# Causal attention after a full softmax: maxima up to the diagonal, clamped sums behind it, key tiles in pairs

### What does this kernel compute?

```python
xn = _layernorm(x, axis=-1)
Q, K, V = ((xn @ W).reshape(b, n, HEADS, HEAD_DIM) for W in (Wq, Wk, Wv))
scores = einsum('bqhd,bkhd->bhqk', Q, K) / sqrt(HEAD_DIM)
alpha = softmax(scores, axis=-1)
alpha = where(tril(ones(n, n)), alpha, 0)
s = einsum('bhqk,bkhd->bqhd', alpha, V)
g = silu(ffn_fp4(xn))
x = x + s * g
```

### What was edited?

A scan now covers query tile q against key tiles 0 to q only, one bank at a time (40 scans of 136 tiles a head instead of 54 units of 256 tiles). What lies behind is scored a second time with the maximum's rows included: for query tiles 3 to 15 in the double-bank buffers that also hold the exponentials' scores, summed in place by ScalarE with a shift of -60; for query tiles 0 to 2 in scan banks, limited to 140 by VectorE into SBUF (`held`), then summed by ScalarE in one instruction each. The rescaling of per-bank sums (`lower`) is gone, the sum is limited to 1e12 and multiplied by exp(60). Key tiles p and 15-p form a pair: 17 tiles of scores in three instructions of 6, 6 and 5 tiles, applied together, with the diagonal products of a pair in different column groups. ScalarE's copies go to VectorE. PSUM is divided into three scan banks, two double banks for exponentials, one for the output. Waits in the loop compute their count from one multiply and one add (`InLoop`).

```diff
-        PROW = 4
-        TB = 2
-        SB = 5
+        SB = 3
+        PAIRS = QT // 2
+        PT = QT + 1
+        PBUF = BUFS
+        MBUF = 2
+        BEHIND_SHIFT = 60.0
+        BEHIND_MOST = 1e12
+        CLAMPED = 3
+        CEILING = BEHIND_SHIFT + 80.0
...
-        ps_scan = ctx.enter_context(nc.psum_tensor("ps_scan", [P, SB * BANK], F32))
-        ps_t = [ctx.enter_context(nc.psum_tensor(f"ps_t{n}", [P, BANK], F32)) for n in range(TB)]
+        ps_s = [ctx.enter_context(nc.psum_tensor(f"ps_s{n}", [P, BANK], F32)) for n in range(SB)]
+        ps_e = [ctx.enter_context(nc.psum_tensor(f"ps_e{n}", [P, 2 * BANK], F32)) for n in range(2)]
...
+        scans = []
+        for p in range(PAIRS):
+            for q in (p, QT - 1 - p):
+                scans += [(q, b * TPB, min(TPB, q + 1 - b * TPB)) for b in range(-(-(q + 1) // TPB))]
...
+        CUTS = ((0, 6), (6, 12), (12, PT))
+        exps = []
+        for p in range(PAIRS):
+            rows_of = [("row", p, a, b) for a, b in CUTS]
+            left = QT - 1 - p
+            half = p + 1 + -(-left // 2)
+            others = []
+            if p < CLAMPED:
+                pass
+            elif left > 8:
+                others += [("behind", p, p + 1, half, 0), ("behind", p, half, QT, 1)]
+            else:
+                others += [("behind", p, p + 1, QT, 0)]
+            if QT - 2 - p != p:
+                others += [("behind", QT - 2 - p, QT - 1 - p, QT, 0)]
+            for k in range(3):
+                exps += rows_of[k:k + 1] + others[k:k + 1]
...
+        clamps = [(q, a, min(TPB, QT - a)) for q in range(CLAMPED) for a in range(q + 1, QT, TPB)]
...
+        OFFSET, ROWS_AT, APPLY_AFTER, CLAMPS_AT, CLAMPS_EVERY = 8, 5, 5, 2, 12
...
+        for e in range(E):
+            u, back = (e - OFFSET, 1) if e >= OFFSET else (e - OFFSET + E, 2)
+            order.append(("exp", u, back))
...
+            order += [(what, n, back) for what, n in after.get(u, [])]
+            if back == 1:
+                order += [(what, n, 2) for what, n in after.get(u + E, [])]
+            while k < S and k * E <= e * S:
+                order.append(("scan", k, 0))
...
+            def clamp(head, c, back):
+
+                q, a, tiles = clamps[c]
+                wait(dve, clamp_scored, C * head + c + 1)
+                if a == q + 1:
+
+                    wait(dve, held_ready, CLAMPED * head + q)
+                dve.tensor_scalar(held[:, (a - q - 1) * P:(a - q - 1 + tiles) * P],
+                                  bank_of("clamp", c, back)[:, 0:tiles * P], CEILING, None, ALU.min).then_inc(clamped, 1)
...
+            def scan(i, n, k):
+                q, key, tiles = scans[k]
+                bank = take_bank(i, ("scan", k, 0))
+                pe.matmul(bank[:, 0:tiles * P], qT[n][0:PR, q * P:(q + 1) * P],
+                          kT[n][0:PR, key * P:(key + tiles) * P], start=True, stop=True).then_inc(scanned, 1)
...
+            def scores(head, m, u):
+
+                wait(pe, exp_ready, E * head + u - 1)
+                out = ps_e[u % 2]
...
+            def apply_pair(head, m, p):
+
+                wait(pe, exp_ready, E * head + exp_of(p, PT - 1) + 1)
...
+                for r, j in enumerate((p, QT - 1 - p)):
+                    for g in range(CG):
+                        first = next((q for q in range(j + 1, QT) if q % CG == g), None)
+                        if first is not None:
+                            at = diagonal_at(p, r) + first - j
+                            end = diagonal_at(p, r) + QT - j
+                            pe.matmul(ps_o[32 * g:32 * g + 32, (first // CG) * P:SLOTS * P], v[:, m, j, :],
+                                      probs_of(m, p)[:, at:end:CG, :], start=(p == 0 and r == 0), stop=False, skip_group_check=True)
+                wait(pe, mask_ready, 2 * PAIRS * head + 2 * p + 2)
+                for r, j in enumerate((p, QT - 1 - p)):
+                    at, g = slice((j // CG) * P, (j // CG + 1) * P), j % CG
+                    pe.matmul(ps_o[32 * g:32 * g + 32, at], v[:, m, j, :], masked[:, p % MBUF, r, 0, :],
+                              start=False, stop=True, skip_group_check=True)
+                    ins = pe.matmul(ps_o[32 * (g ^ 1):32 * (g ^ 1) + 32, at], ones_17[:], masked[:, p % MBUF, r, 1, :],
+                                    start=False, stop=True, skip_group_check=True)
...
+            def exponentials(head, n, u):
+                wait(act, scored, E * head + u + 1)
+                bank = ps_e[u % 2]
...
+                    act.activation(probs_of(n, p)[:, first:last, :].rearrange("p t q -> p (t q)"),
+                                   bank[:, 0:(last - first) * P], ACT.Exp).then_inc(exp_ready, 1)
...
+                    act.activation(both, both, ACT.Exp, bias=-BEHIND_SHIFT,
+                                   accum_out=behind[:, n, part, q:q + 1]).then_inc(exp_ready, 1)
+
+            def sum_held(head, n, q):
+                wait(act, clamped, C * head + last_clamp[q] + 1)
+                scores = held[:, 0:(QT - 1 - q) * P]
+                act.activation(scores, scores, ACT.Exp, bias=-BEHIND_SHIFT,
+                               accum_out=behind[:, n, 0, q:q + 1]).then_inc(held_ready, 1)
```

More of the change, by code:

```diff
@@ L717, in attention @@
         nrows = sb("nrows", [3 * QT, P], BF16)
[L718 to L722, removed]
+        behind = sb("behind", [P, BUFS, 2, QT], F32)
+        bsum = sb("bsum", [P, QT], F32)
+        held = sb("held", [P, (QT - 1) * P], F32)
+        den_behind = sb("den_behind", [P, QT], F32)
+        probs = sb("probs", [P, PBUF, PT, P], F32)
+        masked = sb("masked", [P, MBUF, 2, 2, P], F32)
         causal = sb("causal", [P, 2, P], F32)
@@ L754, in attention @@
[L754 to L773, removed]
@@ L795, in attention @@
[L795 to L812, removed]
@@ new lines, in attention, with exp_of @@
+        E = len(exps)
+        assert E % 2 == 0
+        def exp_of(p, at):
+            return next(u for u in range(E) if exps[u][0] == "row" and exps[u][1] == p and exps[u][2] <= at < exps[u][3])
+        clamps = [(q, a, min(TPB, QT - a)) for q in range(CLAMPED) for a in range(q + 1, QT, TPB)]
+        C = len(clamps)
+        last_clamp = [max(c for c in range(C) if clamps[c][0] == q) for q in range(CLAMPED)]
+        OFFSET, ROWS_AT, APPLY_AFTER, CLAMPS_AT, CLAMPS_EVERY = 8, 5, 5, 2, 12
@@ new lines, in attention @@
+        after = {}
+        for p in range(PAIRS):
+            after.setdefault(exp_of(p, PT - 1) + APPLY_AFTER, []).append(("apply", p))
+        done = exp_of(PAIRS - 1, PT - 1) + APPLY_AFTER
+        for what, k in (("copy", 1), ("turn", 3), ("result", 4), ("inverse", 7), ("gate", 8)):
+            after.setdefault(done + k, []).append((what, 0))
+        after.setdefault(E + 1, []).append(("bsum", 0))
+        for c, (q, a, _) in enumerate(clamps):
+            at = CLAMPS_AT + CLAMPS_EVERY * q + 2 * ((a - q - 1) // TPB)
+            after.setdefault(at, []).append(("clamp", c))
+            if c == last_clamp[q]:
+                after.setdefault(at + 2, []).append(("held", q))
@@ new lines, in attention @@
+        order = [("split", 0, 1)]
+        k = 0
+        for e in range(E):
+            u, back = (e - OFFSET, 1) if e >= OFFSET else (e - OFFSET + E, 2)
+            order.append(("exp", u, back))
+            if exps[u][0] == "row":
+                order += [("mask", 2 * exps[u][1] + r, back) for r in range(2)
+                          if exps[u][2] <= diagonal_at(exps[u][1], r) < exps[u][3]]
+            order += [(what, n, back) for what, n in after.get(u, [])]
[3 more added lines that the diff above has]
+                order.append(("scan", k, 0))
+                if k == ROWS_AT:
+                    order.append(("rows", 0, 1))
+                k += 1
@@ L853, in attention, with bank_of @@
+        names = [z[0] for z in order]
+        assert [names.count(z) for z in ("scan", "exp", "clamp", "held", "mask", "apply", "turn", "gate")] == \
+            [S, E, C, CLAMPED, 2 * PAIRS, PAIRS, 1, 1]
+        ring = [z for z in order if z[0] in ("scan", "clamp", "rows", "turn")]
+        assert len(ring) % SB == 0
+        def bank_of(what, k, back):
+            return ps_s[ring.index((what, k, back)) % SB]
         LOADS = 13
         loaded = [sem(f"loaded{n}") for n in range(BUFS)]
+        rows_set = [sem(f"rows_set{n}") for n in range(BUFS)]
@@ L857, in attention @@
         max_ready = sem("max_ready")
-        sum_ready = sem("sum_ready")
-        negall_ready = sem("negall_ready")
         split_step = sem("split_step")
[L861 to L865, removed]
+        rows_turned = sem("rows_turned")
+        rows_read = sem("rows_read")
+        scored = sem("scored")
+        exp_ready = sem("exp_ready")
+        clamp_scored = sem("clamp_scored")
+        clamped = sem("clamped")
+        held_ready = sem("held_ready")
         mask_ready = sem("mask_ready")
@@ L928, in rows @@
             def rows(i, n):
```

(81 more changed lines are left out.)

315 lines of the change are left out of this document (124 added, 191 removed).

### Where does the old version spend its time?

How to read it: one execution, slowest core, us unless ns; L and a number is a source line. 1 busy time by engine, 2 the same in 40 slices (tenths; PEclk the granted TensorE clock), 3 DMA queues, 4 the chain that set the end, 5 groups by cost and what they waited for, 6 DMA issues and landing times.

```text
span 3729.0 us, 83690 instructions
## 1 busy us (share of the span) xinstructions
PE 3314.9 (89%) x20964; PEld 1464.3 (39%) x20964; DVE 3302.5 (89%) x4879; ACT 2797.3 (75%) x7772; POOL 1764.3 (47%) x3454
## 2 busy tenths in 40 slices
PE   3988889898799999999999999999999999999997
PEld 2645556565233333333333333333333333333332
DVE  7549999999799999999999999999998999999993
ACT  1432222222599999999999999999999999999996
POOL 3337777777144444444444444444444444444444
PEclk9999999999699999999999999999999999999999
DMA  4760000000400010000111111111111111111110
GB/s 145 230 197 0 0 0 0 0 0 0 124 25 25 25 36 25 25 25 24 31 36 27 28 28 28 40 28 28 28 27 34 35 27 28 28 28 40 28 26 32
DMA packets 127824, 143.56 MB, mean 38 GB/s; under 512 B 22528, under 2 KB 106624, under 8 KB 127360
## 3 DMA queue, kind: packets, MB, share of 16 engines
q1 hardware_dynamic: 127360, 138.03, 13.1%
HBM read 86.84 MB, written 50.33 MB: 37 GB/s over the span
## 4 chain that ended last, share of the span: by engine, by line
ACT 24%; PE 23%; issue 17%; DVE 7%; ACTq 1%; POOL 1%; DVEq 0%; SPq 0%; DMA 0%; POOLq 0%
ACT ps_scan L1215 14%; ACT probs L1231 9%; PE ps_scan L1120 9%; PE ps_t L1144 7%; DVE negmax L1082 7%; PE ps_o L1165 6%; PE ps_o L1171 1%; ACTq L1213 1%; ACT lower L1250 0%; POOL masked L1013 0%; DVE r_sb L1089 0%; PE ps_o L1169 0%; ACTq L1227 0%; DVEq L1081 0%; ACT nrows L1222 0%
## 5 line engine op out<-in xcount | busy, mean ns | idle before, releaser
L1082 DVE TENSOR_REDUCE negmax<-ps_scan 128x1 f32<-128x512 f32 (+1 forms) x3456 | 2473.1, 781 | 206.8 <-PE ps_scan L1120 173.7
L1013 POOL TENSOR_TENSOR masked<-probs,causal 128x128 f32<-128x128 f32 x2048 | 879.5, 454 | 1370.2 <-ACT probs L1231 1339.1
L1120 PE MATMUL ps_scan<-kT,qT 96*128 96x512 bf16 x4096 | 1394.3, 394 | 121.3 <-issue 73.1
L1231 ACT ACTIVATE probs<-ps_t 128x512 f32<-128x512 f32 (+3 forms) x2560 | 1329.0, 562 | 154.6 <-PE ps_t L1144 152.6
L1215 ACT ACTIVATE ps_scan<-ps_scan,negmax 128x512 f32<-128x512 f32 (+3 forms) x2304 | 1397.4, 612 | 35.9 <-DVE negmax L1082 32.0
L1144 PE MATMUL ps_t<-qT,kT 99*128 99x512 bf16 (+3 forms) x2560 | 918.5, 360 | 92.9 <-ACT probs L1231 51.5
L1165 PE MATMUL ps_o<-probs,v 128*32 128x384 f32 (+2 forms) x6912 | 700.7, 420 | 0.0
L1120 PEld LDWEIGHTS ps_scan<-kT,qT 96*128 96x128 bf16 x4096 | 366.8, 99 | 535.4 <-ACT ps_scan L1215 254.0
L1215 ACT ACTIVATION_READ_ACCUMULATOR ps_scan<-ps_scan,negmax 128x1 f32 x2304 | 530.8, 230 | 0.0
L1144 PEld LDWEIGHTS ps_t<-qT,kT 99*128 99x128 bf16 x2560 | 246.9, 97 | 678.5 <-ACT probs L1231 482.9
L1169 PE MATMUL ps_o<-masked,v 128*32 128x128 f32 x2048 | 400.1, 277 | 1.1 <-POOL masked L1013 1.1
(11 more groups left out here) (129 smaller groups left out, 2725.6 us busy)
## 6 DMA issues: line engine op xcount, KB each, us to landing
qk_parts<-parts SPq DMA_DIRECT2D x96, 256.0 KB, 3.7
qT<-qk_parts SPq DMA_DIRECT2D x384, 64.0 KB, 2.6
kT<-qk_parts SPq DMA_DIRECT2D x384, 64.0 KB, 2.7
v_rows<-vout SPq DMA_DIRECT2D x16, 1024.0 KB, 5.1
v<-v_rows SPq DMA_DIRECT2D x64, 256.0 KB, 2.8
xg<-in_L_attn_content_dram SPq DMA_DIRECT2D x4, 2048.0 KB, 17.9
x_again<-in_L_attn_content_dram SPq DMA_DIRECT2D x4, 2048.0 KB, 16.2
out_dram<-xg SPq DMA_DIRECT2D x64, 128.0 KB, 2.2
```

The source lines that it names most:

```text
L1013: pool.tensor_tensor(masked[:, j % PROW, a, :], probs[:, j % PROW, j, :], causal[:, a], ALU.mult).then_inc(mask_ready, 1)
L1082: dve.tensor_reduce(negmax[:, n, b, q:q + 1], ps_scan[:, in_scan(k)], AX.X, ALU.max, negate=True).then_inc(max_ready, 1)
L1120: last = pe.matmul(ps_scan[:, at:at + BANK], qT[n][0:PR, q * P:(q + 1) * P], kT[n][0:PR, keys:keys + BANK], start=True, stop=True)
L1231: act.activation(probs[:, j % PROW, a:a + tiles, :].rearrange("p t q -> p (t q)"), ps_t[bank][:, 0:tiles * P], ACT.Exp).then_inc(turn_read, 1)
```

### What were the times without the change?

| what | value |
|---|---|
| median time | 3733.94 us |
| profiled execution, span | 3729.0 us |
| PE (matmul) busy, of the span | 3314.9 us, 89% |
| DVE busy | 3302.5 us, 89% |
| ACT busy | 2797.3 us, 75% |
| POOL busy | 1764.3 us, 47% |
| stretch 2200 to 2600 us (attention): PE, DVE, ACT, POOL busy | 369.49, 368.79, 374.38, 169.84 us of 400 |
| granted TensorE clock in that stretch | 0.98 of full |

### Faster or slower?

Change in run time: +10.7%.

The changed kernel takes 4136.01 us (4134.71 to 4139.9) where the kernel before took 3735.16 us beside it: ratio 1.1075, 95% interval 1.106 to 1.1091. It is 401 us slower, 6.3 us for each of the 64 heads; 3,490 us (3,370 to 3,640) had been predicted. The profiled execution has a span of 4138.1 us.

The account below looks back on a forecast made before the run. VectorE, ScalarE and TensorE bound attention, the slowest setting the gain; afterwards ScalarE at 33 us plus starving leaves 38.5 us a head, 3.8 less, 243 us over 64 heads. Predicted 3,490 us, range 3,370 to 3,640.

Parts of the forecast that it names:

- What limits the kernel before: Attention heads: VectorE, ScalarE and TensorE all over 90% busy, so the gain is what the slowest of the three gives up.
- VectorE and ScalarE's own work: Attention, per head: VectorE falls to 31 us, 9 less; ScalarE from 38.5 to 33 us, then the longest queue.
- TensorE's own work: Attention, per head: TensorE's sum stays near 36 us, a pair of key tiles fitting in about 1.4 us.
- the price of starving ScalarE: Attention, two score buffers: ScalarE runs short during pairs; eight pairs cost 4 to 7 us a head, small exponentials another 1.
- The other side: Attention: pairs as slow as two tiles, exponential handovers stalling ScalarE 0.15 us; 44 us a head, 3,840 us; slower 0.11.

### Why was the prediction wrong?

**The main cause.** The changed kernel is slower because ScalarE and TensorE wait for each other at two double-bank score buffers, and because TensorE's clock falls with these waits. ScalarE takes all its 256 tiles a head (but for 42 held ones) from the two buffers, and one being read leaves at most one ready. In the kernel before it had two chunk banks and five scan banks to draw on. Its idle time rose from 2.8 to 15.1 us a head (stretch 1500 to 3000 us), while its busy time fell only from 39.9 to 34.1: together 6.5 us more, and 6.3 us a head is what the kernel lost. With the same four banks divided into four single buffers, exponentials and sums of at most four tiles and the order of work stretched accordingly, the kernel took 3764.84 us instead of 4136.01: 371 of the 401 us came back, with 7.4 us less idle time a head, though ScalarE had 24 instructions more, and with the mean clock at 0.97 again.

**How much of it is the clock.** The mean granted clock in that stretch was 0.98 before and 0.93 after. A variation with sixteen repeated products in TensorE's long waits holds heads with the same instructions at three clocks: 49.6 us in the mean at 0.93, 47.9 at 0.96 and 46.4 at 1.00. From this some 2.3 us of the 6.3 us a head come by the clock (an estimate: 3.2 us for 0.07, so 2.3 for 0.05), and about 4 from the waits themselves. The clock is no cause of its own: with the long sums cut to 128 columns, or with four single banks, TensorE's 2 us waits are gone (none on ScalarE over 0.9 us), and two heads of three run at 1.00, as in the kernel before. (Every third head of each kernel has one more wait of TensorE, of some 4 us, and a lower clock after it.) From 1500 to 3000 us the clock fell 57 times in the changed kernel, and 11 or 12 times in each of the other three.

**What limits the kernel before.** The prediction took VectorE, ScalarE and TensorE to be all over 90% busy, so that the slowest of the three after the change would set the time. The reading of before was right. The inference failed: afterwards no engine is over 83% busy in that stretch, and handovers set the time. Nor did the prediction follow it: it put TensorE near 36 us and ScalarE at 33, and called ScalarE the longest queue.

**VectorE and ScalarE's own work.** VectorE was estimated at 31 us a head and is busy 30.8 (940.40 / 30.5); ScalarE at 33 and is busy 34.1. Both terms held. So fewer and wider instructions did save what the rows of before say; the saving was real and was not what mattered.

**TensorE's own work.** It was to "stay" near 36 us, but TensorE was busy 369.49 of 400 us before the change, which at the prediction's 42.3 us a head is 39.1. It is 40.6 after, at a granted clock of 0.93 instead of 0.98. With three sums over held scores cut to 128 columns TensorE's work stayed the same and the clock was 0.97: 38.0 us. So the term was 2 us too small at a clock near that of before, and some 2.6 us came from the clock, which the prediction did not reckon with. A pair itself was sized well: 1.43 us in the block read from the trace, 1.4 predicted.

**The step that failed: the price of starving ScalarE.** The prediction saw the mechanism (two score buffers, some 2 us of absence during a pair against 1.2 us of ready work) and priced it at 4 to 7 us a head for eight pairs and 1 for small exponentials. It measured 14.6 us a head where 5 to 8 had been reckoned: 330 waits in 30.5 heads, nearly 11 a head of 1.35 us each; waits with products of a pair in them alone make 12.6. (The prediction's own terms, 33 + 4 to 7 + 1, give 38 to 41 us a head. The 38.5 that it went on with is near their low end; 41 us would have given 3,650 us, outside its range, and still a faster kernel.) Two things were left out. The ready work at a block was less than 1.2 us (the one ready piece was a sum over four tiles): in the block at 2108.16 us of the trace the scores before it had come late, behind a 0.50 us wait of TensorE for VectorE at the ring of three scan banks, and ScalarE ran out 0.79 us after the block began, while it got its next scores after 2.13. And TensorE loses time in the other direction: behind each of two long sums over held scores both buffers were full and it idled about 2 us, in which it neither scanned nor scored, and after which its products ran slower for some microseconds. Where the producer is now blocked by its consumer and now leaves it empty, more pieces between them help; two is the fewest that allows any overlap.

**What the long sums and the limited pieces cost.** Summing only 128 columns of the held scores took 296 us off (3840.25 us), 4.6 us a head for 4.4 us less of ScalarE's work; its idle time stayed at 14.5. So these sums lie on the path that sets the end. That one engine's queue sets it is not shown: TensorE's waits behind the sums went with them, the clock came back to 0.97 (some 1.8 of the 4.6 us, by the estimate above), and the chain that ended last lies for 42% of the span on TensorE and for 11% on ScalarE. Scoring, limiting and summing one piece in place of three or four per tile took the kernel to 3647.46 us, with ScalarE idle 10.6 us a head and the waits before scans for a bank 8.9 us in 1500 where they were 84.8. The limited pieces share three banks with the scans, and this too seems to reach ScalarE; but nine products a head went as well. Both runs leave out work that must be done, so they show where the path lies, not what the change did wrong.

**What was ruled out, and what not.** The pair applied in three separate parts took 4343.81 us: cutting the block costs more than it gives, 2 us a head at the same clock of 0.93. The clock as the whole cause is ruled out: with repeated products in the waits, heads at the full clock took 45.9 to 47.0 us where those of the kernel before took 40.8 to 41.0. That kernel took 4169.26 us, since the repeated products cost nearly what the clock gave back. Leaving out 50 of the 54 off-diagonal products gained only 81 us at a mean clock of 0.77, but a head of that variation at 0.88 took 43.3 us against 47.7 in the changed kernel at 0.93: these products are worth over 4.4 us a head at the same clock. How this divides between TensorE's own work and the starving of ScalarE is open. Open too are the last 30 us between four single banks and the kernel before, and how the gain of the single banks divides between the number of buffers, the shorter reads and the stretched order, none of which was changed alone.

**The other side.** The prediction gave 3,840 us as the strongest way to be slower, from handovers of 0.15 us at each exponential. The direction had 11 chances in 100, and even that case was 300 us short; the real waits were nine times longer, and nearly 11 a head. When three engines all work in turn on a few shared buffers, waits beside the obvious one should have had more weight.

On TensorE's clock and buffers the Trainium skill, page "TensorE: Matmul & The Clock Gate", section "A second HAM failure mode: psum-queue depth-cycling", says that small idle gaps between groups of products, as PSUM banks are cycled through, let the clock swing between its two levels and lower the throughput. This case's trace agrees that it swings and that this costs time (0.93 on average against 0.98 before, some 2.3 us a head by the estimate above); the gap seen before a fall here was a wait of 2 us, not a small one. The section "HAM oscillation — how this bites in real kernels" tells of a kernel to which PSUM double-buffering gave no further gain (126.6 to 125.5 us). Here four single buffers in place of two double ones, with the order of work stretched, gained 371 us, in a kernel whose TensorE also does other work between the fillings.

### What carries over to other kernels?

Fewer, wider instructions save their fixed cost, here some 6 us of ScalarE a head, but in the same PSUM they also halve the number of buffers; if the producer leaves for longer than one read takes, or the consumer holds both buffers for long, count the waits both ways before counting the saving. When every engine's work falls and the time does not, divide each engine's idle time by the pieces of work, and look at what the others did in it. Before a variation's gain is put down to the engine whose work it cuts, compare pieces of work at the same granted clock: the variations here moved it between 0.77 and 0.98, and the clock alone moved a head by 3 us. Don't price a mechanism from one cycle of it: the buffers ahead are as full as the slowest neighbour lets them be.

### What did the runs show of the hardware that was not expected?

Taking work from TensorE can take away its clock: with 50 of 54 off-diagonal products left out the mean granted clock in the stretch fell from 0.93 to 0.77, and its busy time a head from 40.6 only to 39.1 us (1224.23 / 31.3). What the clock is worth shows where heads with the same instructions ran at different clocks: 46.4 us in the mean at 1.00 and 49.6 at 0.93 with repeated products in the waits, and 43.3 at 0.88 and 47.8 at 0.75 with the 50 products left out. After a wait of 2 us in the changed kernel products slow down for some microseconds (its timeline of TensorE, and then its busy times with the granted clock from 2148 to 2152 us):

```profile
2146.97 0.38 PE L1142 MATMUL ps_s<-kT,qT 96*128 96x512 bf16 x1
...
2147.74 0.63 PE L1177 MATMUL ps_s<-kT,qT 99*128 99x512 bf16 x1
```

```profile
2148.00:2152.00 4.00, 4.00 (x33) 2.19 (x32) 1.41 (x4) 1.63 (x5) 0.94 (x2) 0.61 0.00 0
```

A 512-wide product took 0.63 us instead of 0.38, and the granted clock of these 4 us, 0.61, is mostly the lower of its two levels (1.2 GHz). With products repeated in those waits it stayed at the upper (2.4 GHz) in some heads and fell in others, 0.96 on average. In the kernel before it fell only in every third head, which holds a wait of TensorE of some 4 us (0.93 or 0.96), and was 1.00 in all others from the sixth head to the 58th.
